# Graph attention over a dense adjacency: the adjacency laid out in the order of its loads, and every full tile loaded singly

## The chip, the cores and the metric

One Trainium2 chip, the kernel on all 8 cores. Each core works on its own 1024 of the 8192 rows; nothing is exchanged between cores. The metric is device microseconds of the slowest core. The arrangement of the inputs in memory is made on the host ahead of the launch and isn't timed.

## The reference

x is 8192 x 128 (float32), adj 8192 x 8192 (int32, 0 or 1, mostly 0), W 128 x 128, a1, a2, gamma and beta 128 long.

```python
Wh = h @ W_w.T
si = Wh @ a1
sj = Wh @ a2
e = si[:, None] + sj[None, :]
e = jnp.where(e >= 0, e, NEG_SLOPE * e)
e_masked = jnp.where(adj == 0, FILL_VAL, e)
alpha = jax.nn.softmax(e_masked, axis=1)
alpha = jnp.where(all_masked, 0.0, alpha)
agg = alpha @ Wh
elu = jnp.where(agg > 0, agg, jnp.expm1(agg))
return _layer_norm(h + elu, gamma, beta)
```

## The kernel before

Each core turns the order of the nodes so that its own 1024 rows come first, and cuts the 8192 columns (the neighbours) into 64 tiles of 128. Tile t of its adjacency is 128 partitions (neighbours) x 1024 (own rows) of int32, 512 KB; all 64 are 33.5 MB of the 38.6 MB that the core moves. x comes in 16 groups of four tiles (258 KB each, laid out unbroken in `x_flat`), with a 129th column for the softmax's denominator.

The exponential of the leaky sum splits into factors of the row and of the neighbour, so that the weights of a tile need one VectorE instruction over 128 x 1024 (`weights`, L618): the larger of a row factor (`p_one` or `p_two`, in PSUM) and a neighbour's factor (`g_cols`), masked with the adjacency's bits by a minimum (1 stands for a vanishing number). TensorE multiplies each of the tile's 8 blocks of 128 rows with the scaled x tile and adds it up in PSUM over all tiles (`product`, L302; 8 products, in the profile 16 matmul records a tile). ScalarE scales the x tiles (`scale_tile`). The maximum over neighbours isn't known at the start, so the tiles are in three stages (`STAGES`: 0 to 15, 16 to 39, 40 to 63); at a stage's first tile the sums so far are rescaled in place by ScalarE (`rescale`), block by block. VectorE also scores the x groups (L566, `X_AT`: after which tile which group).

All loads and stores are issued by SP, in an order written out by hand (`loads_of`): x groups 0 to 3, tile 0, the small weights (`tail`), then tiles and x groups mixed. Tiles 0 to 15 are loaded one by one (`load_one`, L236). Memory holds the adjacency as `adj_t[pair, partition, tile of the pair, row]`, so one tile is 128 pieces of 4 KB, 8 KB apart. Tiles 16 to 51 are loaded in 18 pairs (`load_adj`, L242), 1 MB each, 8 KB a partition and unbroken over the whole. The last 12 tiles are loaded in two pieces each (`load_end`, L251): first columns 0 to 639 of all of them (`b`, 2.5 KB pieces, 8 KB apart), then 640 to 1023 (`c`, 1.5 KB pieces), as the end is worked off by blocks.

The tiles lie in a ring of 20 buffers (`BUFS`), the weights in a ring of 12 (`SLOTS`). A load of tile t from 20 on waits until VectorE has made the weights of the tile whose buffer it takes; for a pair, of the second of the two:

```python
if t >= BUFS:
    sp.wait_ge(e_ready, t + 1 - BUFS + 1)
```

VectorE waits for the semaphore of its load (`one_loaded`, `adj_loaded` by pairs of buffers, `early_loaded` and `late_loaded` for the end pieces), TensorE for VectorE's `e_ready` and ScalarE's `scaled`. Behind the last tile come transposes, the product with W, the exponential part and the layer norm, in four parts of the blocks.

Of the kernel before, what the change touches and what calls it, by code (L numbers as in the profile page):

```python
# [7 lines left out]
I32 = mybir.dt.int32  # L8
# [6 lines left out]
P = 128  # L15
N = 8192
D = 128
ROWS = N // CORES
NT = N // P
# [5 lines left out]
OWN = ROWS // P  # L25
# [3 lines left out]
BUFS = 20  # L29
SLOTS = 12  # L30
ENDS = 12
BY_BLOCK = 6
SPANS = [(0, 5), (5, OWN)]
AHEAD = 4
FIRST_PAIR = 16

STAGES = [(0, 16), (16, 40), (40, NT)]

# [3 lines left out]
X_AT = {1: 4, 3: 5, 5: 6, 7: 7, 9: 8, 10: 9, 17: 10, 20: 11, 23: 12, 26: 13, 30: 14, 34: 15}  # L42
# [3 lines left out]
def loads_of():  # L46

    order = [f"x{n}" for n in range(FIRST_GROUPS)] + ["a0", "tail"]
    for t in range(1, FIRST_PAIR):
        if t - 1 in X_AT:  # L50
            order.append(f"x{X_AT[t - 1]}")
        order.append(f"a{t}")
    for t in range(FIRST_PAIR, NT - ENDS, 2):
        for before in (t - 1, t):
            if before in X_AT:
                order.append(f"x{X_AT[before]}")
        order.append(f"a{t}")
    for c in range(len(SPANS)):
        order += [f"{'bc'[c]}{t}" for t in range(NT - ENDS, NT)]
    return order  # L60


PARTS = [(0, 3), (3, 5), (5, 7), (7, 8)]
# [2 lines left out]
def stage_of(t):  # L66

    return next(s for s, (t0, t1) in enumerate(STAGES) if t < t1)
# [4 lines left out]
    return next(k for k, (b0, b1) in enumerate(PARTS) if b < b1)  # L73


def gat_kernel(nc, x_flat, adj_t, a_and_w, w_t_and_rows, out):

    ctx = ExitStack()
    with ctx:  # L79
        def sb(name, shape, dt=F32):  # L80
            return ctx.enter_context(nc.sbuf_tensor(name, shape, dt))
# [4 lines left out]
        def sem(name):  # L86
            return ctx.enter_context(nc.semaphore(name))

        adj_sb = sb("adj_sb", [P, BUFS, ROWS], I32)
# [52 lines left out]
        tail_loaded = sem("tail_loaded")  # L142
        rows_wide = sem("rows_wide")
        rows_ready = sem("rows_ready")
        adj_loaded = [sem(f"adj_loaded{k}") for k in range(BUFS // 2)]
        one_loaded = [sem(f'one_loaded{k}') for k in range(FIRST_PAIR)]
        early_loaded = [sem(f'early_loaded{k}') for k in range(ENDS)]
        late_loaded = [sem(f'late_loaded{k}') for k in range(ENDS)]
        consts_ready = sem("consts_ready")
# [22 lines left out]
        e_ready = sem("e_ready")  # L172
# [40 lines left out]
        def span(c):  # L213

            return slice(SPANS[c][0] * P, SPANS[c][1] * P)

        def end_sem(t, c):

            return (early_loaded, late_loaded)[c][t - (NT - ENDS)]
# [7 lines left out]
        @block.sync  # L227
        def _(sp):
            def load_x(n):
                first, count = GROUPS[n]  # L230
                rows = x_flat[first * P * DB:(first + count) * P * DB].rearrange("(p c) -> p c", p=P)
                sp.dma_start(x_sb[:, first:first + count, :].rearrange("p b k -> p (b k)"), rows).then_inc(  # L232
                    x_loaded[n], 16)

            def load_one(t):
                sp.dma_start(adj_sb[:, t, :], adj_t[t // 2, :, t % 2, :]).then_inc(one_loaded[t], 16)  # L236

            def load_adj(t):
                if t >= BUFS:

                    sp.wait_ge(e_ready, t + 1 - BUFS + 1)
                sp.dma_start(adj_sb[:, t % BUFS:t % BUFS + 2, :].rearrange("p a r -> p (a r)"),  # L242
                             adj_t[t // 2, :, :, :].rearrange("p a r -> p (a r)")).then_inc(
                    adj_loaded[t % BUFS // 2], 16)

            def load_end(t, c):

                if c == 0:

                    sp.wait_ge(e_ready, t - BUFS + 1)  # L250
                sp.dma_start(adj_sb[:, t % BUFS, span(c)], adj_t[t // 2, :, t % 2, span(c)]).then_inc(end_sem(t, c), 16)  # L251

            def load_tail():
                sp.dma_start(wgb_sb[:, :], w_t_and_rows).then_inc(tail_loaded, 16)  # L254

            def store(k):
                b0, b1 = PARTS[k]

                sp.wait_ge(out_ready, b1)
                rows = out[b0 * P:b1 * P, :].rearrange("(b p) k -> p b k", p=P)  # L260
                sp.dma_start(rows, work[:, b0:b1, :]).then_inc(out_stored, 16)

            sp.dma_start(aw_sb[:, :], a_and_w).then_inc(w_loaded, 16)
            for load in loads_of():
                if load == "tail":
                    load_tail()
                elif load[0] == "x":
                    load_x(int(load[1:]))
                elif load[0] in "bc":
                    load_end(int(load[1:]), "bc".index(load[0]))  # L270
                elif int(load[1:]) < FIRST_PAIR:
                    load_one(int(load[1:]))
                else:
                    load_adj(int(load[1:]))
            for k in range(len(PARTS)):
                store(k)

            sp.wait_ge(out_stored, 16 * len(PARTS))
# [269 lines left out]
        def _(dve):  # L548
# [67 lines left out]
            def weights(t, part):  # L616
                s = stage_of(t)
                return nc.vector.scalar_tensor_tensor(out=wgt[:, t % SLOTS, part], in0=(p_two, p_one)[s % 2][:, part],  # L618
                                                      scalar=g_cols[:, t:t + 1],
                                                      in1=adj_sb[:, t % BUFS, part].bitcast(U32),  # L620
                                                      op0=ALU.max, op1=ALU.min)

            def tile(t):
                if t >= SLOTS:

                    dve.wait_ge(used, t - SLOTS + 1)
                s = stage_of(t)
                if t == STAGES[s][0] > 0:
                    dve.wait_ge(g_ready, s + 1)
                    dve.wait_ge(p_ready, 2 * (s + 1))  # L630
                if t < FIRST_PAIR:
                    dve.wait_ge(one_loaded[t], 16)
                else:
                    dve.wait_ge(adj_loaded[t % BUFS // 2], 16 * ((t - FIRST_PAIR) // BUFS + 1))
                weights(t, slice(0, ROWS)).then_inc(e_ready, 1)

            def end_tile(t, c):
# [74 lines left out]
            rises(0, 1)  # L712

            dve.wait_ge(g_ready, 1)
            dve.wait_ge(one_loaded[0], 16)
            for h in range(2):
                dve.wait_ge(p_ready, h + 1)
                weights(0, halves(h)).then_inc(half_ready, 1)
# [2 lines left out]
            for t in range(1, NT - ENDS):  # L721
                if t - 1 in X_AT:
                    score(X_AT[t - 1])
                if t - 1 in MAX_AT:
                    part_max(MAX_AT[t - 1])
                if t == 4:
                    leaky(0)
                if t - 3 in MAX_AT:
                    s = MAX_AT[t - 3]
                    whole_max(s)  # L730
                    gaps(s)
                if t - 4 in MAX_AT:
                    rises(MAX_AT[t - 4], 0)
                if t - 5 in MAX_AT:
                    s = MAX_AT[t - 5]
                    rises(s, 1)
                    leaky(s)
                    drops(s)
                tile(t)
# [42 lines left out]
def build_program(nc):  # L782

    def given(name, shape, dt=F32):
        return nc.dram_tensor(name, shape, dt, kind="ExternalInput").ap()

    x_flat = given("x_flat", [NT * P * DB])
    adj_t = given("adj_t", [NT // 2, P, 2, ROWS], I32)
    a_and_w = given("a_and_w", [D, 2 + D])
    w_t_and_rows = given("w_t_and_rows", [D, D + 2])  # L790
    out = nc.dram_tensor("out", [ROWS, D], F32, kind="ExternalOutput").ap()
    gat_kernel(nc, x_flat, adj_t, a_and_w, w_t_and_rows, out)


# [29 lines left out]
```

## Time and profile before

| | us |
|---|---|
| median of 3 runs | 154.75 (154.08 to 156.09) |
| the profiled execution, its time | 153.75 |
| its span on core 2, the slowest | 151.9 |
| spans of all cores | 150.9 to 151.9 |
| granted TensorE clock, mean of the cores | 0.972 to 0.987 |
| TensorE busy | 132.7 (87%) |
| TensorE loading weights | 125.6 (83%) |
| VectorE busy | 113.9 (75%) |
| ScalarE busy | 39.1 (26%) |
| bytes moved | 38.63 MB, mean 254 GB/s |

Time is counted from the span's start. A busy share is a mean over stages with different limits; the stretches matter more. In a list of waits each line names the waiting engine and line, what released it, then total us, how often, and the longest. A timeline line has start, duration, engine, line, operation, the tiles and shapes, a count of merged instructions, and in brackets the idle time ahead of it. A line of stretches (from:to, length) has for each engine the busy time and the number of instructions, then the granted TensorE clock, the busy share of the 16 DMA engines, and GB/s. In a line of DMA issues the last number is the median us from issue to landing. PE is TensorE, PEld its weight load, DVE VectorE, ACT ScalarE, SPq SP's queue.

### The profile page before, as it was taken

To read this page: it belongs to the slowest core of one execution; us is meant where nothing else is said; L and a number is where in the kernel's file an instruction comes from. 1 tells how busy PE (TensorE), PEld (TensorE's weight loads), DVE (VectorE), ACT (ScalarE), POOL (GpSimd) and SP (SyncE) were. 2 spreads that over 40 slices of the span, in tenths; PEclk is the share of its full clock that TensorE was granted. 3 is DMA by queue.
4 is the path that set the end of the run, shared out by engine and by line. 5 is a ranking of instruction groups with operands and counts; after the bars stand their busy time and mean duration, and the time that the engine had idled before them with its cause. 6 is when DMAs were issued, how large, how long until landed. Compare 5 with 4: busy or idle time off the path is not lost.

```text
span 151.9 us, 2917 instructions; the slowest of 8 cores (150.9 to 151.9 us)
## 1 busy us (share of the span) xinstructions
PE 132.7 (87%) x1106; PEld 125.6 (83%) x1106; DVE 113.9 (75%) x296; ACT 39.1 (26%) x127; POOL 4.1 (3%) x12
## 2 busy tenths in 40 slices
PE   4969999949569987999999999999999999989800
PEld 2637898939469987999999999999999999979700
DVE  0598888677388865987886999987996997068283
ACT  3018900000017892000000025892000000270430
POOL 2000000000000000000000000000000000003011
PEclk9999999999999999999999999999999999999985
DMA  5889999999999999999999999999999940001101
GB/s 112 189 198 337 371 309 239 291 356 232 284 395 357 317 289 308 335 344 345 329 344 342 330 347 356 334 308 282 331 341 281 315 170 13 0 0 53 37 0 52
DMA packets 12046, 38.63 MB, mean 254 GB/s; under 512 B 1280, under 2 KB 4096, under 8 KB 9728
## 3 DMA queue, kind: packets, MB, share of 16 engines
q1 hardware_dynamic: 12032, 38.44, 79.9%
q8 instruction: 9, 0.15, 0.4%
q14 instruction: 5, 0.04, 0.1%
HBM read 37.91 MB, written 0.52 MB: 253 GB/s over the span
## 4 chain that ended last, share of the span: by engine, by line
PE 53%; DMA 30%; SPq 7%; DVE 3%; ACT 2%; issue 2%; POOL 0%; POOLq 0%; DVEq 0%
PE acc L302 52%; DMA adj_sb<-adj_t 30%; SPq L236 4%; SPq L232 3%; DVE wgt L618 1%; ACT work L495 1%; PE p_one L368 1%; ACT agg L501 1%; POOL rstd L768 0%; PE p_one L356 0%; POOLq L79 0%; PE p_two L368 0%; SPq L254 0%; DVE agg L665 0%; DVE stats L673 0%
## 5 line engine op out<-in xcount | busy, mean ns | idle before, releaser
L302 PE MATMUL acc<-x_sb,wgt 128*128 128x129 f32 x896 | 103.4, 276 | 6.2 <-DVE wgt L618 6.2
L302 PEld LDWEIGHTS acc<-x_sb,wgt 128*128 128x128 f32 x896 | 101.3, 192 | 7.8 <-DVE wgt L618 7.5
L618 DVE SCALAR_TENSOR_TENSOR wgt<-p_two,g_cols,adj_sb 128x1024 f32<-128x1024 f32 (+3 forms) x53 | 51.9, 1018 | 11.4 <-DMA adj_sb<-adj_t 10.8
L618 DVE SCALAR_TENSOR_TENSOR wgt<-p_one,g_cols,adj_sb 128x1024 f32<-128x1024 f32 x24 | 30.0, 1280 | 8.2 <-DMA adj_sb<-adj_t 7.0
L473 ACT ACTIVATE x_sb<-x_sb,q_cols 128x128 f32<-128x128 f32 x56 | 17.0, 418 | 0.1
L302 PE MATMUL acc<-own_scaled,wgt 128*128 128x129 f32 x128 | 15.6, 279 | 0.8 <-DVE wgt L618 0.6
L302 PEld LDWEIGHTS acc<-own_scaled,wgt 128*128 128x128 f32 x128 | 14.7, 192 | 1.9 <-DVE wgt L618 1.4
L439 ACT ACTIVATE g_cols<-gap 128x24 f32<-128x24 f32 (+1 forms) x3 | 0.6, 216 | 55.6 <-DVE gap L587 55.6
L566 DVE CUSTOM_DVE_ANT_0 junk<-x_sb,work 128x128 f32<-128x128 f32 x64 | 14.5, 287 | 0.3 <-DMA x_sb<-x_flat 0.3
L480 ACT COPY sums<-acc 128x258 f32<-128x258 f32 (+2 forms) x4 | 1.5, 376 | 31.9 <-PE acc L302 31.9
L290 PE MATMUL acc<-zeros 128*128 128x387 bf16 x24 | 6.6, 419 | 1.9 <-POOL zeros L776 1.9
L768 POOL TENSOR_TENSOR rstd<-var_eps,minus_half 128x2 f32<-128x2 f32 (+2 forms) x4 | 3.0, 739 | 144.7 <-DVE var_eps L684 144.7
L656 DVE SCALAR_TENSOR_TENSOR work<-work,x_sb 128x256 f32<-128x256 f32 (+2 forms) x4 | 1.7, 423 | 6.5 <-ACT work L495 6.5
L554 DVE CUSTOM_DVE_ANT_0 junk<-x_sb,work 128x128 f32<-128x128 f32 x8 | 1.9, 289 | 5.7 <-ACT work L505 5.7
L290 PEld LDWEIGHTS acc<-zeros 128*128 128x128 bf16 x24 | 2.8, 119 | 3.7 <-POOL zeros L776 1.9
L566 DVE DVE_READ_ACCUMULATOR2_ANT s_cols<- 128x1 f32 x64 | 5.3, 83 | 0.0
L467 ACT ACTIVATE acc<-acc,shrink 128x129 f32<-128x129 f32 x16 | 4.3, 359 | 2.1 <-PE acc L302 2.1
L432 ACT ACTIVATE p_two<-agg 128x512 f32<-128x512 f32 x4 | 2.4, 598 | 5.3 <-DVE agg L601 5.3
L297 PEld LDWEIGHTS p_one<-ident,si_cols 128*128 128x128 f32 x16 | 2.2, 212 | 1.3 <-DVE si_cols L554 1.3
L700 DVE SCALAR_TENSOR_TENSOR work<-work,rstd,wide_sb 128x128 f32<-128x128 f32 x8 | 2.5, 348 | 0.9 <-POOL rstd L768 0.8
L297 PE MATMUL p_one<-ident,si_cols 128*128 128x128 f32 x16 | 2.6, 307 | 0.2
L368 PE MATMUL p_one<-wgb_sb,num_t 128*128 128x128 f32 x12 | 2.0, 292 | 0.7 <-ACT num_t L487 0.7
(58 smaller groups left out, 45.3 us busy)
## 6 DMA issues: line engine op xcount, KB each, us to landing
adj_sb<-adj_t SPq DMA_DIRECT2D x18, 1024.0 KB, 26.8
adj_sb<-adj_t SPq DMA_DIRECT2D x16, 512.0 KB, 17.0
x_sb<-x_flat SPq DMA_DIRECT2D x16, 258.0 KB, 17.3
adj_sb<-adj_t SPq DMA_DIRECT2D x12, 320.0 KB, 20.7
adj_sb<-adj_t SPq DMA_DIRECT2D x12, 192.0 KB, 10.9
out<-work SPq DMA_DIRECT2D x2, 128.0 KB, 2.0
out<-work SPq DMA_DIRECT2D x1, 192.0 KB, 3.3
aw_sb<-a_and_w SPq DMA_DIRECT2D x1, 65.0 KB, 1.9
```

What stands on the lines that cost most here:

```text
L232: sp.dma_start(x_sb[:, first:first + count, :].rearrange("p b k -> p (b k)"), rows).then_inc(x_loaded[n], 16)
L236: sp.dma_start(adj_sb[:, t, :], adj_t[t // 2, :, t % 2, :]).then_inc(one_loaded[t], 16)
L290: nc.tensor.matmul(acc[:, n % BANKS, 0:3 * DB], zeros[:, 0:P], zeros[:, :], start=True, stop=True, skip_group_check=True)
L297: mm = nc.tensor.matmul(p_one[:, b * P:(b + 1) * P], si_cols[:, b:b + 1].broadcast_to([P, P]), ident[:, :], start=True, stop=True)
L302: return nc.tensor.matmul(acc_of(b), wgt[:, t % SLOTS, b * P:(b + 1) * P], table_of(t), start=False, stop=t == NT - 1, skip_group_check=True)
L368: mm = nc.tensor.matmul(blocks_of(k, proj_ps[k])[:, b - b0, :], num_t[:, b, :], wt_sb[:, :], start=True, stop=True)
L467: nc.scalar.activation(acc_of(b), acc_of(b), ACT.Copy, scale=shrink[:, s, b:b + 1]).then_inc(rescaled, 1)
L473: nc.scalar.activation(table_of(t)[:, 0:D], x_sb[:, t, 0:D], ACT.Copy, scale=q_cols[:, t:t + 1]).then_inc(scaled, 1)
L566: ins = nc.vector.tensor_tensor_reduce(junk[:, n % 2, k, :], x_sb[:, t, 0:D], v2_row, 1.0, 0.0, ALU.mult, ALU.add, s_cols[:, t:t + 1])
L618: return nc.vector.scalar_tensor_tensor(out=wgt[:, t % SLOTS, part], in0=(p_two, p_one)[s % 2][:, part], scalar=g_cols[:, t:t + 1], in1=ad ...
L700: nc.vector.scalar_tensor_tensor(out=work[:, b, :], in0=work[:, b, :], scalar=rstd[:, b:b + 1], in1=beta_sb[:, :], op0=ALU.mult, op1=ALU.a ...
L768: nc.gpsimd.tensor_tensor(rstd[:, b0:b1], var_eps[:, b0:b1], minus_half[:, b0:b1], ALU.pow).then_inc(rstd_ready, 1)
```

## The change

The host lays the adjacency of each core out as one flat array, `adj_flat`, in the order in which the loads come, each load one unbroken stretch (`pieces_of` gives each load's start, tile and columns). Tiles 0 to 51 are each loaded singly, 512 KB, 4 KB a partition; the pairs are gone, and with them `load_one` and `FIRST_PAIR`. The end pieces keep their shapes and order and are unbroken in memory too. A load of tile t from 20 on waits for the weights of tile t - 20. There is one semaphore for each of the 20 buffers, counted up by 16 with each use. The x groups keep their places ahead of the same tiles, except that those placed within a pair now come between its two tiles. No instruction of TensorE, VectorE or ScalarE is changed besides the semaphores waited for.

```diff
 def loads_of():
     order = [f"x{n}" for n in range(FIRST_GROUPS)] + ["a0", "tail"]
-    for t in range(1, FIRST_PAIR):
+    for t in range(1, NT - ENDS):
         if t - 1 in X_AT:
             order.append(f"x{X_AT[t - 1]}")
-        order.append(f"a{t}")
-    for t in range(FIRST_PAIR, NT - ENDS, 2):
-        for before in (t - 1, t):
-            if before in X_AT:
-                order.append(f"x{X_AT[before]}")
         order.append(f"a{t}")
...
+def pieces_of():
+
+    pieces, first = {}, 0
+    for load in loads_of():
+        if load[0] not in "abc":
+            continue
+        t = int(load[1:])
+        c0, c1 = (0, OWN) if load[0] == "a" else SPANS["bc".index(load[0])]
+        pieces[load] = (first, t, c0 * P, c1 * P)
+        first += P * (c1 - c0) * P
+    return pieces
...
-        adj_loaded = [sem(f"adj_loaded{k}") for k in range(BUFS // 2)]
-        one_loaded = [sem(f'one_loaded{k}') for k in range(FIRST_PAIR)]
+        adj_loaded = [sem(f"adj_loaded{k}") for k in range(BUFS)]
...
-            def load_one(t):
-                sp.dma_start(adj_sb[:, t, :], adj_t[t // 2, :, t % 2, :]).then_inc(one_loaded[t], 16)
+            pieces = pieces_of()
+
+            def piece(load):
+                first, t, c0, c1 = pieces[load]
+                return adj_flat[first:first + P * (c1 - c0)].rearrange("(p c) -> p c", p=P)
 
             def load_adj(t):
                 if t >= BUFS:
 
-                    sp.wait_ge(e_ready, t + 1 - BUFS + 1)
-                sp.dma_start(adj_sb[:, t % BUFS:t % BUFS + 2, :].rearrange("p a r -> p (a r)"),
-                             adj_t[t // 2, :, :, :].rearrange("p a r -> p (a r)")).then_inc(
-                    adj_loaded[t % BUFS // 2], 16)
+                    sp.wait_ge(e_ready, t - BUFS + 1)
+                sp.dma_start(adj_sb[:, t % BUFS, :], piece(f"a{t}")).then_inc(adj_loaded[t % BUFS], 16)
...
-                sp.dma_start(adj_sb[:, t % BUFS, span(c)], adj_t[t // 2, :, t % 2, span(c)]).then_inc(end_sem(t, c), 16)
+                sp.dma_start(adj_sb[:, t % BUFS, span(c)], piece(f"{'bc'[c]}{t}")).then_inc(end_sem(t, c), 16)
...
-                if t < FIRST_PAIR:
-                    dve.wait_ge(one_loaded[t], 16)
-                else:
-                    dve.wait_ge(adj_loaded[t % BUFS // 2], 16 * ((t - FIRST_PAIR) // BUFS + 1))
+                dve.wait_ge(adj_loaded[t % BUFS], 16 * (t // BUFS + 1))
```

## Rows read from the trace of the kernel before

**Rows 1.** Chain that ended last, pieces in time: start us, us, what.

```profile
30.02 24.68 DMA adj_sb<-adj_t
...
56.13 31.36 PE acc L302 x272
```

**Rows 2.** Waits of TensorE, 13 to 57 us.

```profile
PE acc L302 <- DVE wgt L618: 7.1, 8, 2.2
```

**Rows 3.** Waits of VectorE, 20 to 57 us.

```profile
DVE wgt L618 <- DMA adj_sb<-adj_t: 10.0, 8, 2.3
```

**Rows 4.** Waits of SP's queue, whole span.

```profile
SPq L242 <- DVE wgt L618: 26.9, 14, 6.5
```

**Rows 5.** Timeline of TensorE: first tile, tile 8, tile 35, last products.

```profile
13.88 2.02 PE L302 MATMUL acc<-own_scaled,wgt 128*128 128x129 f32 x16
...
33.26 5.63 PE L302 MATMUL acc<-x_sb,wgt 128*128 128x129 f32 x48 [1.87 <-DVE wgt L618]
...
87.55 12.67 PE L302 MATMUL acc<-x_sb,wgt 128*128 128x129 f32 x110
...
141.80 0.83 PE L302 MATMUL acc<-x_sb,wgt 128*128 128x129 f32 x6
```

**Rows 6.** Stretches: busy us by engine, granted clock, DMA share, GB/s.

```profile
20.00:40.00 20.00, 15.96 (x134) 15.01 (x132) 13.08 (x45) 0.00 (x0) 0.00 (x0) 1.00 0.99 275
...
48.00:60.00 12.00, 11.29 (x98) 10.81 (x96) 8.70 (x19) 9.92 (x35) 0.00 (x0) 1.00 0.99 307
...
84.00:96.00 12.00, 12.00 (x110) 12.00 (x109) 11.86 (x25) 3.44 (x12) 0.00 (x0) 1.00 1.00 344
104.00:112.00 8.00, 8.00 (x74) 8.00 (x73) 6.71 (x7) 0.00 (x0) 0.00 (x0) 1.00 0.95 320
...
104.00:128.00 24.00, 24.00 (x218) 24.00 (x217) 20.27 (x27) 0.00 (x0) 0.00 (x0) 1.00 0.82 270
```

**Rows 7.** DMA issues to landing: a0, a15, a16, a26, a34, c63.

```profile
adj_sb<-adj_t SPq DMA_DIRECT2D x1, 512.0 KB, 8.9
...
adj_sb<-adj_t SPq DMA_DIRECT2D x1, 512.0 KB, 21.1
...
adj_sb<-adj_t SPq DMA_DIRECT2D x1, 1024.0 KB, 22.3
...
adj_sb<-adj_t SPq DMA_DIRECT2D x1, 1024.0 KB, 24.9
...
adj_sb<-adj_t SPq DMA_DIRECT2D x1, 1024.0 KB, 24.8
...
adj_sb<-adj_t SPq DMA_DIRECT2D x2, 192.0 KB, 8.5
```

**Rows 8.** SP's loads of `adj_sb`: duration ns min/median/max, first and last issue us.

```profile
L251 SPq DMA_DIRECT2D adj_sb<-adj_t x24: 328/732/7565, 81.3 to 119.3; - x24
L242 SPq DMA_DIRECT2D adj_sb<-adj_t x18: 327/1952/6563, 27.3 to 79.7; - x18
L236 SPq DMA_DIRECT2D adj_sb<-adj_t x16: 432/814/3583, 3.1 to 25.9; - x16
```

**Rows 9.** Timeline of SP: issues of a26 and a34, each first of its row.

```profile
44.52 2.98 SPq L242 DMA_DIRECT2D adj_sb<-adj_t  x2
...
58.50 21.48 SPq L242 DMA_DIRECT2D adj_sb<-adj_t  x9
```

**Rows 10.** DMA packets in 20 to 40, 84 to 96, 104 to 112 us.

```profile
DMA packets 1775, 5.51 MB, mean 275 GB/s; under 512 B 198, under 2 KB 198, under 8 KB 1767
...
DMA packets 566, 4.13 MB, mean 344 GB/s; under 512 B 63, under 2 KB 63, under 8 KB 63
...
DMA packets 1025, 2.56 MB, mean 320 GB/s; under 512 B 114, under 2 KB 114, under 8 KB 984
```

**Rows 11.** VectorE's weights by line: count, busy us, mean ns of one.

```profile
L618 DVE SCALAR_TENSOR_TENSOR wgt<-p_one,g_cols,adj_sb 128x1024 f32<-128x1024 f32 x24 | 30.1, 1280 | 7.4 <-DMA adj_sb<-adj_t 6.6 <-PE acc L302 0.7
```

More of the change, by code:

```diff
@@ L34 @@
 AHEAD = 4
-FIRST_PAIR = 16
 STAGES = [(0, 16), (16, 40), (40, NT)]
@@ L73, in part_of, with gat_kernel @@
     return next(k for k, (b0, b1) in enumerate(PARTS) if b < b1)
-def gat_kernel(nc, x_flat, adj_t, a_and_w, w_t_and_rows, out):
+def gat_kernel(nc, x_flat, adj_flat, a_and_w, w_t_and_rows, out):
     ctx = ExitStack()
@@ L270, in _ @@
                     load_end(int(load[1:]), "bc".index(load[0]))
-                elif int(load[1:]) < FIRST_PAIR:
-                    load_one(int(load[1:]))
                 else:
@@ L714, in _ @@
             dve.wait_ge(g_ready, 1)
-            dve.wait_ge(one_loaded[0], 16)
+            dve.wait_ge(adj_loaded[0], 16)
             for h in range(2):
@@ L787, in build_program @@
     x_flat = given("x_flat", [NT * P * DB])
-    adj_t = given("adj_t", [NT // 2, P, 2, ROWS], I32)
+    adj_flat = given("adj_flat", [NT * P * ROWS], I32)
     a_and_w = given("a_and_w", [D, 2 + D])
@@ L791, in build_program @@
     out = nc.dram_tensor("out", [ROWS, D], F32, kind="ExternalOutput").ap()
-    gat_kernel(nc, x_flat, adj_t, a_and_w, w_t_and_rows, out)
+    gat_kernel(nc, x_flat, adj_flat, a_and_w, w_t_and_rows, out)
 def kernel(x, adj, L0_gnn_W_w, L0_gnn_a1, L0_gnn_a2, L0_gnn_gamma, L0_gnn_beta):
@@ L818 @@
         rows = np.concatenate([rows[:, first:], rows[:, :first]], axis=1)
-        adj_t = rows.reshape(ROWS, NT // 2, 2, P).transpose(1, 3, 2, 0)
-        maps.append({"x_flat": x_flat, "adj_t": np.ascontiguousarray(adj_t), **shared})
+        adj_t = rows.reshape(ROWS, NT, P).transpose(2, 1, 0)
+        adj_flat = np.concatenate([adj_t[:, t, c0:c1].reshape(-1) for _, t, c0, c1 in pieces_of().values()])
+        maps.append({"x_flat": x_flat, "adj_flat": adj_flat, **shared})
     results = run_bass_kernel_spmd(nc, maps, core_ids=list(range(CORES))).results
```

## The prediction

> **What bounds the kernel now.** I read the pieces of the chain that ended last first [rows 1]. Up to 54.7 us the chain lies in loads of the adjacency, from 56.1 us on it is TensorE's products of line 302, the first 272 records of them in one piece. So there are two stages with different limits, and an average over the span would mislead.
>
> Next I read TensorE's own waits [rows 2]. Between 13 and 57 us it waits 7.1 us, eight times, each time for weights made by VectorE at L618. VectorE in the same stretch waits 10.0 us, eight times, for the adjacency [rows 3]. So the stall passes from DMA through VectorE to TensorE. The timeline of TensorE [rows 5] gives places: every tile is 16 matmul records (8 products, two records each). Tile 0 starts at 13.88, tile 8 at 33.26 after an idle 1.87; counted on in sixteens, tile 18 starts at 56.13.
>
> How late is TensorE, then? In the undisturbed stretch 104 to 128 it issues 218 records in 24 us [rows 6], 0.110 us each, 1.76 us a tile. Tile 18 would start at 13.88 + 18 x 1.76 = 45.6; it starts at 56.13, 10.6 us late. Tiles 18 to 34 (272 records) then last 31.36 us [rows 1], over 1.83 a tile: TensorE looks full there, yet it loses a further 1.3 us, because loads arrive just as it needs them. Tile 35 starts at 87.55 [rows 5], where 75.5 would be the undisturbed start: **12.1 us late in all**. That is what better loads can win at the most, before other limits. Behind tile 35 the loads run ahead: the last piece lands at 119.3 + 8.5 = 127.8, and TensorE's last products start at 141.8 [rows 5, 7, 8].
>
> **Why the loads are late.** All 16 DMA engines are busy (share 0.99 in every stretch up to 96 us), so rate is what counts, not issue [rows 6]. From 20 to 40 us, where the single loads and some x groups travel, the rate is 275 GB/s; 307 from 48 to 60, where pairs and x groups do; 344 from 84 to 96, where only pairs travel. I also worked the rate out from landings (issue plus time to landing, one load per row, [rows 7 to 9]), since a load is there only when its slowest engine is done. a0 lands at 3.1 + 8.9 = 12.0, a15 at 25.9 + 21.1 = 47.0; between lie 15 loads of 0.524 MB, six x groups of 0.264 and a small one, 9.5 MB: **271 GB/s**. Pair a16 lands at 27.3 + 22.3 = 49.6, a26 at 44.5 + 24.9 = 69.4: five pairs and four x groups, 6.30 MB in 19.8 us: **318**. a34 lands at 58.5 + 24.8 = 83.3: 4.72 MB in 13.9 us: **340**. So the single loads with 4 KB pieces at an 8 KB pitch come in a quarter slower than the pairs.
>
> Is it the piece's length, or the pitch? From packets and shares [rows 6, 10]: in 84:96 some 500 packets of 8 KB took 16 x 12 x 0.99 us, 378 ns each, 46 ns per 1000 bytes. In 104:112 nearly all packets are 2.5 KB pieces; without the short ones, which carry semaphores, 911 packets (mean 2.8 KB) took 16 x 8 x 0.95 us, 133 ns each, 47 per 1000 bytes. In 20:40 there are 1577 (mean 3.5 KB), 201 ns each, 57 per 1000 bytes. Short packets are thus nearly as good as long ones, and the dear ones are neither the longest nor the shortest. That speaks against length. It does not convict the pitch either: the 2.5 KB pieces lie at the same 8 KB pitch and are cheap. What is peculiar to the dear stretch is half of each 8 KB block taken in 4 KB pieces, or simply the time at which it runs.
>
> **The change part by part.**
>
> (a) The 16 first loads read unbroken 512 KB. Same bytes, same number of DMAs. Cost or gain: the rate. Bounds: 271 (nothing changes) and 344 (as in 84:96).
>
> (b) 18 pairs become 36 singles: 18 more DMAs and 18 x 128 more packets. SP issues one in 0.33 us where nothing blocks it [rows 8]; 18 x 0.33 = 5.9 us on a queue that at this line alone already waits 26.9 us for VectorE [rows 4], so it is hidden. If that cover were gone they would still be one issue per 1.5 us of transfer. Of the rate, the bounds are 275 (all 4 KB packets behave like 20:40) and 344.
>
> (c) The wait before a full load at t >= 20 is for tile t - 20 instead of t - 19, so it opens one tile earlier, and a tile is usable when its own 0.524 MB has landed, not the pair's 1.049. For the first of a pair that is 0.524 / 0.318 = 1.6 us. Nothing else is queued on SP behind that wait but x groups, and they go earlier too. One semaphore per buffer instead of per two: no instruction more on VectorE.
>
> (d) The end pieces (b, c) become unbroken. Their rate is already 320 [rows 6], and they land well before TensorE needs them: no gain now. The cover: TensorE starts the last block's products at 141.8, 14 us behind the last landing. If TensorE runs up to 10 us earlier, 4 us are left, and the loads move earlier with it.
>
> (e) Host layout: not in the device time. Engines' instructions are otherwise the same.
>
> **The sum.** For a rate R of landings after a0 (12.0 us), tile 34 needs 34 x 0.524 + 11 x 0.264 + 0.07 = 20.8 MB. It lands at 12.0 + 20.8/R, VectorE adds 1.3, and the undisturbed start is 13.88 + 34 x 1.76 = 73.7. For R I take 0.312 MB/us: between 307 (48:60, pairs mixed with x, as most of the early loads will be) and 318 (landings of that mix). 12.0 + 66.7 = 78.7, + 1.3 = 80.0, so TensorE is 6.3 us late there instead of 12.1. Gain 5.8 us. Later tiles are no worse: tile 51 needs 30.0 MB, lands at 108.2, ready 109.5, undisturbed 103.6, 5.9 late. So the profiled span 151.9 becomes 146.1. That execution's own time is 153.75 (1.85 around the span), the median of the runs 154.75; the gain is taken from the median: 154.75 - 5.8 = **149.0**.
>
> Other rates by the same sum: 300 gives a gain of 3.2, 325 a gain of 8.5, 344 would leave almost no lateness at tile 34 and then other limits hold. These I put at 2.5 us, a judgement: the rescale of the accumulators at tile 16 is now hidden by waits for loads, and VectorE, which needs 1.28 a tile [rows 11], scores an x group at every second tile besides while TensorE needs 1.76. So at most 9.6, or 145.1.
>
> The Trainium skill ("DMA: Bandwidth & Descriptors", section "iDMA fabric - 4 AXI ports for 8 engines, asymmetric across TPBs") states about 702 GB/s in total for two cores of a pair that stream 4 KiB rows at once; that is an estimate of 351 for one. The nearest row here is 344, with 8 KB packets, and no row before the change has unbroken 4 KB ones; by 351 the sum would end at the 9.6 above.
>
> **Rivals.**
>
> 1. The early rate stays at 271, since the slowness belongs to the stretch and not to the pitch. The pairs' parts then bring only (c): from a15 at 47.0, tile 34 needs 19 loads and five x groups, 11.3 MB, at the 330 between 318 and 340: 81.2 instead of 83.3. Gain 2.1, 152.7. For it: the cheap 2.5 KB pieces at the same pitch. Against it: all the singles fall in it, and the rate rises as soon as they end.
>
> 2. Slower: 4 KB packets, or loads of half the size, are dear in themselves, and now the whole stream is made of them. Place: every load from tile 16 on; price: R = 275 [rows 6]. Tile 51 lands at 12.0 + 109 = 121.0, ready 122.3, 18.7 late; before, it was 12.1 and what the rescale at tile 40 adds, for which I count 1 (a wait for loads would hide it). Loss 5.6, 160.3. It decides from R about 290 downwards; 281 costs 2%. For it: the singles are the slow stretch. Against: the 2.5 KB pieces. The rule of the Trainium skill ("DMA: Bandwidth & Descriptors", section "Bandwidth") is to batch DMAs to at least 1 MiB, and it speaks for this rival. By the trace 16 single loads were issued before the first pair with about 20 us to landing each, so many are in flight at once and a fixed cost per load lies beside other loads.
>
> 3. The full gain: R above 325, 145.1 to 146.5, the first 35 tiles then held by VectorE and the rescale.
>
> **How the numbers follow.** My case, R 300 to 325 (gain 3.2 to 8.5): 0.38. Rival 3: 0.18. Rival 1 and its neighbours between 284 and 300: 0.28. Rival 2: 0.16. Faster by over 2% (over 3.1 us, which is about what a measurement of this kernel can tell from no change) is my case and rival 3, 0.56; within 2% 0.28; slower 0.16. The range 145 to 156 holds my case, rivals 1 and 3 and the mildest part of rival 2; the likeliest case alone is 146.3 to 151.6.
>
> **What would show it.** The landing of a15 near 12.0 + 9.5/0.312 = 42.5 instead of 47.0, the rate of 20:40 above 305, TensorE's waits for L618 before 57 us down from 7.1 to under 4, its tile 18 starting before 52, and the last products of the chain about 6 us earlier. a15 at 47 with a rate of 275 would be rival 1; a rate under 290 at 84 to 96 us, with TensorE waiting there, rival 2. The forecast is wrong if unbroken reads don't raise the early rate, or if the rate of pure singles later falls below that of pairs by more than a tenth.

## The result, and the profile after

The changed kernel takes 147.77 us (147.51 to 148.27, 4 runs) against 154.62 of the kernel before beside it: a ratio of 0.9546, with a 95% interval of 0.947 to 0.962, 6.9 us. The profiled execution takes 147.51; its slowest core's span is 145.6 where it was 151.9, and the mean span of the eight cores is 144.7 where it was 151.5.

The waits of TensorE between 13 and 57 us, then those of VectorE between 20 and 57, as in [rows 2] and [rows 3]:

```profile
PE acc L307 <- DVE wgt L623: 1.0, 2, 0.8
```

```profile
DVE wgt L623 <- DMA adj_sb<-adj_flat: 5.1, 9, 1.2
```

TensorE waited 7.1 us, eight times; now 1.0, twice. VectorE's waits are halved. The stretches, columns as in [rows 6]:

```profile
20.00:40.00 20.00, 19.94 (x176) 19.54 (x175) 18.05 (x51) 0.94 (x3) 0.00 (x0) 1.00 1.01 335
48.00:60.00 12.00, 11.21 (x98) 10.83 (x97) 9.80 (x24) 3.59 (x13) 0.00 (x0) 1.00 1.01 325
84.00:96.00 12.00, 12.00 (x107) 11.85 (x107) 10.20 (x12) 9.87 (x35) 0.00 (x0) 1.00 0.98 310
104.00:112.00 8.00, 8.00 (x74) 8.00 (x74) 6.71 (x8) 0.00 (x0) 0.00 (x0) 1.00 1.01 315
```

The DMA engines were as busy before as now (last column but one), yet from 20 to 40 us they move 335 GB/s instead of 275, and TensorE issues 176 records instead of 134. Later it is the other way round: 310 instead of 344 from 84 to 96 us.

Landings of a0, a15 and a35 in the list of DMA issues (last number: us from issue to landing):

```profile
adj_sb<-adj_flat SPq DMA_DIRECT2D x1, 512.0 KB, 7.2
...
adj_sb<-adj_flat SPq DMA_DIRECT2D x1, 512.0 KB, 17.4
...
adj_sb<-adj_flat SPq DMA_DIRECT2D x1, 512.0 KB, 18.1
```

Their issues in SP's timeline:

```profile
3.06 0.43 SPq L251 DMA_DIRECT2D adj_sb<-adj_flat  x1
...
22.91 1.36 SPq L251 DMA_DIRECT2D adj_sb<-adj_flat  x1
...
60.99 1.50 SPq L251 DMA_DIRECT2D adj_sb<-adj_flat  x1
```

a0 is issued at 3.06 and lands at 10.3 (12.0 before), a15 at 22.9 and lands at 40.3 (47.0 before), a35 at 60.99 and lands at 79.1. So a0 to a15 came at 9.5 / 30.0 = 317 GB/s instead of 271, and from there to a35 at 311.

The timeline of TensorE, against [rows 5]:

```profile
13.87 2.02 PE L307 MATMUL acc<-own_scaled,wgt 128*128 128x129 f32 x16
...
54.82 25.49 PE L307 MATMUL acc<-x_sb,wgt 128*128 128x129 f32 x224 [0.78 <-DVE wgt L623]
80.15 0.39 PE L313 MATMUL p_two<-ident,top 128*128 128x128 f32 x2
80.49 37.56 PE L307 MATMUL acc<-x_sb,wgt 128*128 128x129 f32 x332
118.46 5.18 PE L307 MATMUL acc<-x_sb,wgt 128*128 128x129 f32 x44 [0.40 <-DVE wgt L623]
...
135.52 0.83 PE L307 MATMUL acc<-x_sb,wgt 128*128 128x129 f32 x6
```

Tile 35 starts at 80.49 instead of 87.55, 5.0 us behind the undisturbed 75.5. The last products start at 135.52 instead of 141.80: 6.3 us of those 7.1 arrive at the end. A new wait stands at 118.46, and the pieces of the chain show why:

```profile
60.99 18.07 DMA adj_sb<-adj_flat
...
82.11 20.00 DMA adj_sb<-adj_flat
...
103.23 14.19 DMA adj_sb<-adj_flat
...
118.46 5.18 PE acc L307 x44
```

Before, the chain left the loads at 54.7 us; now it goes through loads until 117. It follows the last wait back and so shows where slack is missing, not how much time is lost: behind 57 us the wait of 0.40 is TensorE's only one for weights. The later loads now come at about TensorE's own pace.

### The profile page after: what moved, and what is told of

Same layout as the page of the kernel before. It is cut to its first block, busy times and chain, and to the rows that moved or that the text cites. A ratio compares the mean times of both kernels' runs of the same rounds, so it can differ in the third digit from the quotient of the medians.

```text
span 145.6 us, 2935 instructions; the slowest of 8 cores (143.8 to 145.6 us)
## 1 busy us (share of the span) xinstructions
PE 131.9 (91%) x1106; PEld 125.5 (86%) x1106; DVE 115.4 (79%) x296; ACT 38.9 (27%) x127; POOL 4.1 (3%) x12
## 4 chain that ended last, share of the span: by engine, by line
PE 35%; DMA 34%; SPq 16%; DVE 6%; issue 3%; ACT 2%; POOL 1%; POOLq 0%; DVEq 0%
DMA adj_sb<-adj_flat 34%; PE acc L307 33%; SPq L251 10%; SPq L238 6%; DVE wgt L623 5%; ACT work L500 1%; PE p_one L373 1%; ACT agg L506 1%; POOL rstd L770 1%; PE p_one L361 0%; POOLq L86 0%; SPq L261 0%; PE p_two L373 0%; DVE agg L667 0%; DVE stats L675 0%
## 5 line engine op out<-in xcount | busy, mean ns | idle before, releaser
L623 DVE SCALAR_TENSOR_TENSOR wgt<-p_two,g_cols,adj_sb 128x1024 f32<-128x1024 f32 (+3 forms) x53 | 52.6, 1020 | 8.8 <-DMA adj_sb<-adj_flat 6.9
L623 DVE SCALAR_TENSOR_TENSOR wgt<-p_one,g_cols,adj_sb 128x1024 f32<-128x1024 f32 x24 | 30.7, 1283 | 6.1 <-DMA adj_sb<-adj_flat 4.5
L307 PE MATMUL acc<-own_scaled,wgt 128*128 128x129 f32 x128 | 15.0, 276 | 0.3 <-DVE wgt L623 0.2
```

What stands on the lines that cost most here:

```text
L307: return nc.tensor.matmul(acc_of(b), wgt[:, t % SLOTS, b * P:(b + 1) * P], table_of(t), start=False, stop=t == NT - 1, skip_group_check=True)
```

## The experiments

Each kernel was timed against the kernel before on the same chip. They ran on several chips, and ratios can differ by some 0.004 with no difference between the kernels (the changed kernel itself gave 0.9546 and 0.9582). The rates are means over the eight cores of one profiled execution, GB/s. "Tile 35" is the mean over the cores of the start of the column maximum just ahead of tile 35, the point where the prediction's sum was made; "span" the mean of the eight spans. The short column of 6 to 12 us exaggerates, since the six us behind it make up for part: from 6 to 18 us the kernel before has 286, the changed one 310, the one with 8 KB of its own 246; from 6 to 40 us they have 287, 327 and 278.

| kernel | ratio to before (95%) | rate 6-12 | 20-40 | 40-60 | 84-96 | tile 35 | span |
|---|---|---|---|---|---|---|---|
| before | 1 | 230 | 281 | 336 | 341 | 86.9 | 151.5 |
| changed | 0.9546 (0.947-0.962) | 291 | 336 | 317 | 311 | 79.6 | 144.7 |
| changed, again | 0.9582 (0.954-0.963) | 294 | 334 | 315 | 313 | 79.9 | 145.1 |
| unbroken, pairs kept | 0.9580 (0.954-0.962) | 294 | 336 | 321 | 343 | 81.6 | 146.3 |
| changed, pairs' waits | 0.9600 (0.956-0.964) | 288 | 333 | 316 | 312 | 82.2 | 146.8 |
| changed, old layout to tile 15 | 0.9883 (0.984-0.993) | 231 | 278 | 334 | 312 | 85.3 | 150.3 |
| old layout, all singles | 1.0118 (1.007-1.017) | 231 | 282 | 322 | 330 | 88.2 | 152.8 |
| first 16 at 8 KB of their own | 1.0146 (1.009-1.020) | 191 | 298 | 316 | 337 | 89.2 | 154.1 |
| first 16 at 8 KB + 256 B | 0.9729 (0.967-0.978) | 289 | 305 | 338 | 330 | 82.3 | 147.8 |
| first 16 at 6 KB | 0.9533 (0.948-0.958) | 292 | 336 | 314 | 315 | 79.8 | 145.1 |
| all full tiles at 6 KB | 0.9631 (0.958-0.968) | 290 | 335 | 314 | 315 | 79.7 | 145.0 |
| old layout, pairs from tile 2 | 0.9662 (0.960-0.972) | 231 | 329 | 337 | 342 | 82.0 | 147.2 |
| old layout, pairs to 15, then singles | 1.0009 (0.998-1.004) | 232 | 323 | 288 | 326 | 86.5 | 152.2 |
| unbroken, singles to 35, then pairs | 0.9587 (0.953-0.964) | 288 | 333 | 317 | 324 | 79.5 | 145.5 |

**Which part of the change.** The first four kernels take the two parts of the change apart: the layout, and the pairs made singles.

Layout alone, pairs kept (shown against the changed kernel):

```diff
-    for t in range(1, NT - ENDS):
+    for t in range(1, FIRST_PAIR):
...
+    for t in range(FIRST_PAIR, NT - ENDS, 2):
...
+        order.append(f"p{t}")
...
+        count = 2 if load[0] == "p" else 1
+        first += P * (c1 - c0) * P * count
...
```

> Only the layout is changed: every load reads one unbroken stretch, but tiles 16 to 51 are still loaded in pairs (8 KB a partition) with the waits of the kernel before. Theory A (the gain comes from the unbroken reads of the first 16 tiles): the rate from 20 to 40 us rises from 275 to about 335 GB/s as in the changed kernel, a15 lands near 41 instead of 47, and the pairs keep 340; tile 34 is usable about 1 us later than in the changed kernel, since a pair lands whole; time 147 to 149. Rival B (the gain comes from the single loads and their finer waits): 153 to 155.

Measured: 148.94, ratio 0.9580, early rate 336. Its slowest core:

```profile
20.00:40.00 20.00, 19.92 (x174) 19.40 (x173) 17.77 (x51) 0.87 (x3) 0.00 (x0) 1.00 0.99 336
```

Nearly the whole of the gain is there with the pairs kept; rival B fell.

The old layout put back for the first 16 tiles of the changed kernel:

```diff
+                if t < 16:
+                    return adj_first[t // 2, :, t % 2, :]
...
```

> The changed kernel with one part undone: tiles 0 to 15 are read again as 4 KB pieces at an 8 KB pitch, two tiles sharing each 8 KB block; all else as in the changed kernel, single unbroken loads from tile 16 on. Theory A: the early rate falls back to 275, a15 lands near 47, and what is left of the gain is the finer grain of the loads, about 2 us: 152 to 153.5. Rival B: 148 to 149.

Measured: 153.57, ratio 0.9883. 20 to 40 us of its slowest core, as in [rows 6]:

```profile
20.00:40.00 20.00, 15.95 (x133) 15.01 (x132) 13.69 (x45) 0.00 (x0) 0.00 (x0) 1.00 0.98 278
```

One load line undone, and the early rate and TensorE's 133 records are those of the kernel before. What remains is 1.8 us, close to the price of rival 1 of the prediction (2.1). So the reads of the first 16 tiles are what costs, and theory A holds for them.

Singles alone, in the old layout:

```diff
-                return adj_flat[first:first + P * (c1 - c0)].rearrange("(p c) -> p c", p=P)
+                return adj_t[t // 2, :, t % 2, c0:c1]
...
```

> Only the singles are changed: the layout in memory is that of the kernel before, all 52 full tiles are loaded singly, each as 4 KB pieces at an 8 KB pitch. Theory A (reading half of each 8 KB block is dear wherever it is done): the rate stays at 270 to 285 over the whole stream, TensorE waits for loads up to the end, 158 to 161. Rival C (the slowness belonged to the first 40 us, whatever the layout): the early rate stays low but later singles run at 320 or more, 152 to 153.5.

Measured: 156.99, ratio 1.0118: slower than before, but not the 158 to 161 of theory A and not the 152 to 153.5 of rival C either. The slow rate doesn't last: 282 from 20 to 40 us, then 322, 330 from 84 to 96, at the same pitch. These are rival C's rates, but its time was missed by 3.5 us: from 40 to 80 us the pitch still gives 324, where unbroken singles behind the same slow start (the kernel just above) give 336, and tile 35 starts at 88.2 instead of 85.3. So both theories missed something.

The waits of the pairs put into the changed kernel:

```diff
-                    sp.wait_ge(e_ready, t - BUFS + 1)
+                    sp.wait_ge(e_ready, t - t % 2 + 1 - BUFS + 1)
...
+                if 16 <= t and t % 2 == 0:
+                    dve.wait_ge(adj_loaded[(t + 1) % BUFS], 16 * ((t + 1) // BUFS + 1))
```

> The changed kernel with the waits of the pairs: from tile 16 on VectorE starts an even tile only when the odd one behind it has landed too, and a load waits for the second tile of its pair of buffers. Loads and layout as in the changed kernel. If the finer grain is worth what was worked out (0.524 MB / 0.318), 1 to 2 us slower than the changed kernel: 149 to 149.8. If it is worth nothing, since TensorE is ahead by the ring of weights, 147.8.

Measured: 149.4, ratio 0.9600. In the profiled executions tile 35 starts 2.3 to 2.6 us later than in the two of the changed kernel, and the mean span is 1.7 to 2.1 longer. By the timed ratios the difference to the changed kernel is 0.2 to 0.5% with intervals that overlap, so its price in time isn't settled between nothing and 1 us or so; at tile 35 it is there.

**What about the old layout is slow.** "Unbroken" is two things at once: no gaps, and no pitch of 8 KB. Three kernels change only the place of the first 16 tiles. They differ in the number of 4-byte words from one piece's start to the next, 2048 in the first:

```diff
+                if t < 16:
+                    return adj_first[t, :, 0:ROWS]
...
+    adj_first = given("adj_first", [16, P, 2048], I32)
...
```

8 KB, 2048 words, and nothing else ever read from the other half:

> The changed kernel, with tiles 0 to 15 each in a place of its own in which every 4 KB piece is followed by 4 KB that nothing ever reads: the 8 KB pitch of the kernel before, but no two loads share an 8 KB block. Theory P (the pitch is dear in the early stretch): the rate from 20 to 40 us stays at 275 to 285 GB/s and a15 lands near 47, 153 to 154. Rival S (the sharing of blocks by loads that are in flight together is dear): the rate is about 335 and a15 lands near 41, 148 to 148.5.

Measured: 157.17, ratio 1.0146. The rate is 191 from 6 to 12 us and 298 from 20 to 40. So rival S fell: nothing is shared, and it is slow all the same. Theory P has the direction, but its numbers (275 to 285, 153 to 154) were missed too. The fair comparison is the changed kernel with the old layout to tile 15: same pitch, same later loads, 0.9883. So something beside the pitch costs a further 2.6%. In this layout every piece starts at the same place of its 8 KB block, in the old one half of the tiles start 4 KB later; whether that is the reason was not tried.

6 KB, 1536 words:

> As the kernel with an 8 KB pitch of its own, but with 6 KB between the pieces' starts (4 KB read, 2 KB never read). Theory P in its narrow form (a pitch that is a power of two makes the 16 engines meet in the same places): rate about 335, 148 to 148.5. In its broad form (any read that leaves gaps is dear): 280 to 300, 151 to 154.

Measured: 147.56, ratio 0.9533, as fast as the changed kernel. The slowest core of each, 20 to 40 us, 8 KB first, 6 KB second:

```profile
20.00:40.00 20.00, 15.72 (x113) 15.41 (x112) 13.09 (x42) 0.00 (x0) 0.00 (x0) 0.83 0.97 297
```

```profile
20.00:40.00 20.00, 19.83 (x174) 19.36 (x173) 18.07 (x51) 0.94 (x3) 0.00 (x0) 1.00 1.00 335
```

Both kernels read 4 KB pieces with gaps. The gaps cost nothing; the 8 KB between the starts does. (In the first row the granted clock is down to 0.83 of 2.4 GHz, partly at the lower level of 1.2 GHz, behind a wait of TensorE of 4.3 us: the 64 matmul records behind that wait take 10.34 us, 0.162 each, where 32 ahead of it took 4.03, 0.126. That is part of this core's loss; the other cores stood at 0.91 to 1.00.)

8 KB and 256 bytes, 2112 words:

> As the kernel whose first 16 tiles lie at an 8 KB pitch of their own (157.2 us), with the pitch lengthened by 256 bytes to 8448. If the exact power of two is what is dear, a small pad cures it: rate from 20 to 40 us about 335, ratio to the kernel before 0.95 to 0.957. If it is a question of which larger blocks are hit, 256 bytes drift too slowly and the rate stays at 280 to 300, ratio 1.0 to 1.02.

Measured: 150.37, ratio 0.9729: between the two, so both expectations were missed. From 6 to 12 us the cure is whole (289), from 20 to 40 it is small (305).

The Trainium skill ("DMA: Bandwidth & Descriptors", section "Latency and other measured facts") has row pitches of 4 MiB and 8 MiB that halve a copy's rate (2 MiB takes a fifth off), at 4 MiB restored by 4 KiB of padding and not by 192 bytes, and advises contiguous tiles or a padded pitch. These runs show a like effect at 8 KB, smaller and strong only in part of the stream: 281 instead of 336 GB/s, cured by 2 KB less, partly cured by 256 bytes more. Whether it has the same cause is not shown.

Pairs from tile 2 on in the kernel before:

```diff
-FIRST_PAIR = 16
+FIRST_PAIR = 2
```

> The kernel before in its own layout, with pairs from tile 2 on instead of from tile 16: 8 KB a partition and unbroken, from the start. If the early stretch is slow only for pieces that leave gaps, its rate from 20 to 40 us rises to 330 or more, and the coarser loads cost 1 to 2 us of it in the first tiles: 149 to 151. If the old place in memory or the time itself were the cause, the rate stays near 280 and the time at 155 or above.

Measured: 149.48, ratio 0.9662, early rate 329. Its slowest core:

```profile
20.00:40.00 20.00, 18.16 (x155) 17.40 (x154) 16.37 (x53) 0.00 (x0) 0.00 (x0) 1.00 0.99 327
```

Without touching the layout, one constant brings three quarters of the gain: a pair in the old layout has no gaps and takes whole 8 KB blocks. The place in memory and the time are excluded as causes by themselves.

**When it is slow.** The old layout turned round, pairs to tile 15, singles at the 8 KB pitch from 16 on:

```diff
+        if 2 <= t < 16:
+            if t % 2 == 0:
...
+                order.append(f"p{t}")
...
+        else:
+            order.append(f"a{t}")
...
```

> Old layout turned round: tiles 2 to 15 in unbroken pairs, then tiles 16 to 51 singly as 4 KB pieces at the 8 KB pitch. With the pitch in the first tiles the rate from 20 to 40 us was 278 to 284 GB/s, yet later singles at the same pitch ran at about 324 to 330. Theory L (the pitch is dear only while the stream is fresh, in its first 40 us): 20 to 40 us partly fast, from 40 us on 320 or more, TensorE waits little, 149 to 151.5. Rival K (the pitch is dear for as long as it has not yet driven the engines apart, whenever it begins): the rate falls to 280 for some 20 us after tile 16, so from about 45 to 65 us, and the time is 153 to 156.

Measured: 155.09, ratio 1.0009. Core 0, from 20 and from 40 us:

```profile
20.00:40.00 20.00, 18.68 (x157) 17.73 (x157) 16.77 (x56) 0.24 (x2) 0.00 (x0) 1.00 0.99 326
40.00:60.00 20.00, 18.03 (x158) 17.64 (x157) 14.88 (x32) 10.82 (x37) 0.00 (x0) 1.00 0.99 293
```

The slow stretch moved with the singles: 323 from 20 to 40 over the cores, 288 from 40 to 60, then 323 again from 60 to 80. So it isn't the first 40 us of the run but the first stretch of the pitch, whenever it begins: here some 20 us, in the kernel of singles in the old layout up to about 40. The two kernels load the same tiles from 16 on, with the same x groups between them, at the same pitch; from 40 to 60 us the one that comes from pairs runs at 288, the other at 322. So the x groups aren't the reason; what went before is the difference that is left. Rival K's rate and time came; its reason (that the pitch drives the engines apart until they no longer meet) was not tried by itself and stays open.

**A better version?** The changed kernel loses rate late (311 from 84 to 96 us, unbroken pairs 343). The kernel with unbroken pairs, with singles to tile 35 and pairs from 36:

```diff
-FIRST_PAIR = 16
+FIRST_PAIR = 36
```

> Unbroken layout, singles up to tile 35 and pairs from 36 to 51. In the changed kernel the rate from 84 to 96 us is 311 GB/s over the cores, with unbroken pairs from tile 16 on it was 343, and the finer grain matters most up to tile 35. If the late dip comes from the single loads, the rate there returns to about 340 and the time is 147 to 147.7 on a chip where the changed kernel takes 147.8 (ratio to the kernel before 0.950 to 0.954). If TensorE is not held by loads so late, no change.

Measured: 148.4, ratio 0.9587. The late rate rises to 324 only, and nothing is won. So the late dip isn't a matter of the single loads alone.

All full tiles at 6 KB:

```diff
+PITCH = 1536
...
-        first += P * (c1 - c0) * P
+        first += P * (PITCH if load[0] == "a" else (c1 - c0) * P)
...
+                if load[0] == "a":
+                    return adj_flat[first:first + P * PITCH].rearrange("(p c) -> p c", p=P)[:, 0:ROWS]
...
```

> The changed kernel with all 52 full tiles at a 6 KB pitch (4 KB read, 2 KB never read), not only the first 16. For the first 16 the 6 KB pitch was as fast as unbroken reads. If gaps cost nothing anywhere: 0.950 to 0.957 of the kernel before. If 6 KB also lifts the late rate (311 GB/s from 84 to 96 us in the changed kernel) towards the 343 of pairs, TensorE's lateness at tile 35 shrinks by 1 us or more: 0.943 to 0.95.

Measured: 149.09, ratio 0.9631. Both expected ranges were missed. Tile 35 (79.7), the late rate (315) and the spans (145.0) are those of the changed kernel, and its ratio lies within the noise of the 0.9582 measured beside it: no better. None of the versions beats the changed kernel clearly. The changed kernel itself, once more:

> The changed kernel as it is, beside the others on the same chip, as a yardstick: ratio to the kernel before 0.9546, as first measured, within 0.004.

Measured: 148.24, ratio 0.9582 (0.954 to 0.963): 0.0036 from the first, so differences of that size between kernels measured on different chips mean nothing. The second measurement is the yardstick for the three kernels on its chip: 8 KB and 256 bytes, all full tiles at 6 KB, and pairs to 15.

## Why the prediction held, and where its steps missed

**Place and size.** The time was forecast at 149.0, it is 147.8; the gain 5.8, it is 6.9. The place was right: the loads ahead of tile 35, passed on through VectorE, and TensorE's lateness of 12.1 us at tile 35 as the most to be had. It fell to 5.0, where 6.3 had been worked out for tile 34.

**The rate R.** Taken as 0.312. Measured 0.317 up to a15 and 0.311 from there to a35. That the mean came out is in part luck, since it hides a course that the prediction didn't have: 336 from 20 to 40 us, 317 from 40 to 60, 336 from 60 to 80 (means of the cores). The term that was mis-sized is the start: the sum let a0 land at 12.0 as before, but it landed at 10.3, because a0 itself had been one of the dear reads. On cores 0, 2, 5 and 7 it needs 8.4 to 9.1 us in the four kernels that read it in the old layout, 7.1 to 7.7 in the changed kernel, with unbroken pairs and at 6 KB. That is 1.7 us, more than the 1.1 us by which the gain was short; with 10.3 in its place the sum gives 4.6 us late. The signs asked for came: a15 at 40.3 (42.5 expected, 47.0 before), TensorE's waits 1.0 (under 4), 335 GB/s (over 305), tile 18 at about 48 by count (before 52), the last products 6.3 us earlier (about 6).

**(a), the early singles.** Right that they carry the gain (0.9580 with the layout alone, back to 0.9883 when only they are undone), wrong in what was said of the cause. The singles also weren't "a quarter slower than the pairs": 271 against 340 is a fifth. "It does not convict the pitch either: the 2.5 KB pieces lie at the same 8 KB pitch and are cheap" was a false acquittal: the 2.5 KB pieces run late in the stream, and by then 4 KB pieces at that pitch are cheap too (330 GB/s from 84 to 96 us in the kernel of singles in the old layout). Comparing two kinds of packet from different times of the run mixed up kind and time. The range held all the same, since both ends of R were kept: that is not owed to the reading of the cause.

**(b), pairs made singles.** The bound was 275 to 344. Unbroken singles run at 317 from 40 to 60 us, 336 from 60 to 80 and 311 from 84 to 96; unbroken pairs at 321, 336 and 343. (From 20 to 40 us both kernels load the same unbroken singles.) So there is next to no difference up to 80 us and a tenth from 84 to 96; the prediction named "more than a tenth" as its breaking point. That the size of the loads is the cause of the late dip is not shown: pairs from tile 36 on reach only 324 there, and unbroken singles reach 337 and 330 in the kernels whose first 16 tiles lie at 8 KB and at 8 KB and 256 bytes. The dip stays with a 6 KB pitch (315) and is smaller in the old layout (330). Its cause is open. The new wait of 0.40 us at 118.46 and the 0.8 us of the gain that didn't arrive between tile 35 and the end lie in this stage. The 18 more DMAs stayed hidden, as worked out: SP's queue still waits 28.2 us for VectorE at the line of the full tiles.

**(c), the finer grain.** Forecast 1.6 us for a pair's first tile. At tile 35 it is 1.7 to 2.6 us (81.6 and 82.2 against 79.6 and 79.9); in the profiled spans 1.2 to 2.1; in the timed ratios within the intervals. By the profiles the finer grain wins early and part of that is lost again late, which fits that layout alone does as well as the whole change (0.9580 against 0.9546 and 0.9582).

**(d), the end pieces.** Not tried by itself. No wait for the late pieces before or after is long enough to matter, apart from the 0.40 at 118.46.

**The rivals.** Rival 1 (early rate stays) didn't come, but the kernel with the early layout undone comes close to this case: 1.8 us of gain, 2.1 worked out. Rival 2: that 4 KB packets are dear in themselves is excluded by 336 GB/s with nothing longer than 4 KB; whether loads of half the size cost something from 84 us on is open, as said under (b). The rule of the Trainium skill ("DMA: Bandwidth & Descriptors", section "Bandwidth") for loads of at least 1 MiB did not decide the time here: with many loads in flight, 512 KB ones in the same layout came out equal (0.9582 and 0.9580), though from 84 to 96 us the 1 MB ones ran faster (343 against 311). Of the 351 GB/s that the prediction estimated from the Trainium skill ("DMA: Bandwidth & Descriptors", section "iDMA fabric - 4 AXI ports for 8 engines, asymmetric across TPBs") for 4 KiB rows, the runs show 336 early and 311 late. Rival 3 asked for R above 325, by the sum a lateness of at most 3.6; neither came, and the 2.5 us put down for other limits were not put to the test.

## What to carry to other kernels

When loads are the bound and all DMA engines are busy, compare the bytes moved in stretches with the same share: a stretch at 275 where another does 340 may be a read pattern that can be changed, and not a limit. Vary the pitch alone (a pad, another block size), and move the pattern to another stretch of the run: here that told the 8 KB pitch from gaps, from packet size and from time. It does not tell why 8 KB is dear; that it is a power of two is no explanation, as the unbroken 4 KB is one too and fast. If a layout can't be changed, taking whole blocks in fewer, larger loads can bring most of the gain, here with one constant.

## What the hardware showed that was not expected

- 4 KB pieces whose starts lie 8 KB apart came at 281 GB/s a core (8 cores at once) between 20 and 40 us; 6 KB apart at 336, 4 KB apart at 336, 8 KB and 256 bytes apart at 305. With gaps that no load reads, 8 KB apart gave 246 from 6 to 18 us, where 4 KB and 6 KB apart gave 310 and 311.
- The penalty fades: after 20 us in one kernel and about 40 in another the same pitch runs at 320 to 330, still 12 below unbroken singles from 40 to 80 us (324 against 336), and it starts anew when the pitch begins later (288 from 40 to 60 us after unbroken pairs at 323). Why is open.
- Every engine is busy and the rate still changes with the stretch: in the unbroken layout 336 from 20 to 40 us, 317 (singles) and 321 (pairs) from 40 to 60, 336 from 60 to 80, and for singles 311 from 84 to 96. The cause is open.
